# The counting stage of a graph network: source rows as two scaled fp16 parts, one fp16 copy of the counts, and a range test

**Profile.** How to read it: one execution, slowest core, us unless ns; L and a number is a source line. 1 busy time by engine, 2 the same in 40 slices (tenths; PEclk the granted TensorE clock), 3 DMA queues, 4 the chain that set the end, 5 groups by cost and what they waited for, 6 DMA issues and landing times.

```text
span 2433.8 us, 47315 instructions
## 1 busy us (share of the span) xinstructions
PE 2369.9 (97%) x16121; PEld 1981.3 (81%) x16121; DVE 1927.3 (79%) x3252; ACT 1286.1 (53%) x2174; POOL 584.7 (24%) x679
## 2 busy tenths in 40 slices
PE   7999889999999999989999999899999999999997
PEld 5777667877777777766666666799999999999997
DVE  8999966666666666567776775799989898989897
ACT  2333378888888888724444444554343334343433
POOL 5999910000000001044343442000101010101010
PEclk9999989999999999999999999999999999999999
DMA  2111133333333333341242201455464646464643
GB/s 80 48 47 46 34 120 123 123 126 139 132 123 123 124 124 138 131 152 33 75 118 77 76 31 42 119 130 107 93 124 93 123 88 126 92 123 92 126 92 84
DMA packets 416749, 243.11 MB, mean 100 GB/s; under 512 B 333872, under 2 KB 408368, under 8 KB 410320
## 3 DMA queue, kind: packets, MB, share of 16 engines
q1 hardware_dynamic: 408336, 231.40, 34.6%
q10 hardware_dynamic: 7056, 6.43, 0.8%
q0 software_dynamic: 1200, 3.28, 0.5%
HBM read 48.25 MB, written 112.48 MB: 66 GB/s over the span
## 4 chain that ended last, share of the span: by engine, by line
PE 49%; issue 34%; POOL 2%; DMA 1%; SPq 0%; ACT 0%; DVE 0%; POOLq 0%; ACTq 0%
PE b_pagg L1533 24%; PE u_hf L664 10%; PE u_mo L648 7%; PE b_pcounts L1544 6%; POOL d_rstd L1917 2%; PE u_tp L637 2%; PE u_tp L708 0%; DMA u_agg<-agg 0%; DMA e_pair<-in_pairs,e_idx_now 0%; SPq L596 0%; ACT b_counts L1572 0%; ACT b_counts L1573 0%; SPq L169 0%; SPq L173 0%; DMA agg<-b_sums 0%
## 5 line engine op out<-in xcount | busy, mean ns | idle before, releaser
L1943 PE MATMUL d_acc<-d_rows_high,d_weights_high 128*128 128x258 f32 x2401 | 678.7, 283 | 7.4 <-DVE d_weights_low L1799 5.3
L1944 PE MATMUL d_acc<-d_rows_low,d_weights_high 128*128 128x258 f32 x2401 | 677.5, 282 | 0.0
L1945 PE MATMUL d_acc<-d_rows_high,d_weights_low 128*128 128x258 f32 x2401 | 677.0, 282 | 0.0
L1533 PE MATMUL b_pagg<-x_parts,b_counts 128*128 128x512 f32 x2401 | 608.9, 403 | 0.0
L1888 ACT CAST d_weights_high<-d_weights 128x896 fp32r<-128x896 f32 x343 | 323.6, 945 | 480.6 <-PE d_acc L1945 257.2
L1533 PEld LDWEIGHTS b_pagg<-x_parts,b_counts 128*128 128x128 f32 x2401 | 437.9, 189 | 92.4
L1943 PEld LDWEIGHTS d_acc<-d_rows_high,d_weights_high 128*128 128x128 f32 x2401 | 454.1, 189 | 7.9 <-issue 7.9
L1944 PEld LDWEIGHTS d_acc<-d_rows_low,d_weights_high 128*128 128x128 f32 x2401 | 454.1, 189 | 0.0
L1945 PEld LDWEIGHTS d_acc<-d_rows_high,d_weights_low 128*128 128x128 f32 x2401 | 454.0, 189 | 0.0
L1799 DVE TENSOR_TENSOR d_weights_low<-d_weights,d_weights_high 128x896 fp32r<-128x896 f32 x343 | 372.5, 1086 | 46.4 <-ACT d_weights_high L1888 44.9
L1791 DVE SCALAR_TENSOR_TENSOR d_weights<-d_s_exp,d_t_cap,d_counts 128x896 f32<-128x896 f16 (+1 forms) x343 | 392.5, 1145 | 7.6 <-issue 6.2
(11 more groups left out here) (171 smaller groups left out, 2772.3 us busy)
## 6 DMA issues: line engine op xcount, KB each, us to landing
edge_counts<-b_counts SPq DMA_DIRECT2D x49, 1568.0 KB, 5.2
node_table<-u_table SPq DMA_DIRECT2D x7, 903.0 KB, 4.9
qx<-in_x SPq DMA_DIRECT2D x49, 128.0 KB, 2.0
x_table<-x_tile ACTq DMA_DIRECT2D x49, 128.0 KB, 1.7
agg<-b_sums SPq DMA_DIRECT2D x49, 128.0 KB, 4.2
u_x<-x_table SPq DMA_DIRECT2D x7, 896.0 KB, 5.3
u_agg<-agg SPq DMA_DIRECT2D x7, 896.0 KB, 7.4
u_nodes<-in_x SPq DMA_DIRECT2D x7, 896.0 KB, 5.1
```

Source lines behind the costliest of these rows:

```text
L1533: last = nc.tensor.matmul(pagg[:, o, :], ca[:, o, hi, :], x1_parts[:, hi].rearrange("p m d -> p (m d)"), start=(hi == 0), stop=(hi == TILE ...
L1943: nc.tensor.matmul(acc[:, r, 0:HT], a, high[:, t, :], start=(t == 0), stop=False)
L1944: nc.tensor.matmul(acc[:, r, 0:HT], a, low[:, t, :], start=False, stop=False)
L1945: return nc.tensor.matmul(acc[:, r, 0:HT], b, high[:, t, :], start=False, stop=(t == TILES - 1))
```

**Old kernel.**

| | us |
|---|---|
| time, median of 3 runs (2433.0 to 2441.94) | 2437.64 |
| span of the profiled execution | 2433.8 |
| TensorE busy | 2369.9 (97%) |
| VectorE busy | 1927.3 (79%) |
| ScalarE busy | 1286.1 (53%) |
| GpSimd busy | 584.7 (24%) |
| summing products (L1533), share of the chain that ended last | 24% |
| counting products (L1544), share of that chain | 7% |

**Computes.**

```python
Q = (x @ Wq).reshape(N, H, D); K = ...; V = (x @ Wv).reshape(N, H, D)
score = softmax(einsum('nhd,ngd->nhg', Q, K) / sqrt(D), axis=-1)
x1 = einsum('nhg,ngd->nhd', score, V).reshape(N, H * D)
msg = x1[dst] * x1[src]
attn_out = segment_sum(msg, dst, num_segments=N)
...
```

**Modification.** The two parts of `x1` become fp16: the high part is 256 times `x1` rounded, the low part is 256 x 2048 times the remainder. The counts' fp16 copy alone is kept, serves as the sum's weights too, and the fp32r copy goes away. The two halves of the sum are scaled back where they are read out of PSUM. For fp16's range, ScalarE squares each tile of `v` and sums it by row, and VectorE adds to the verdict of the counting path a test of the largest sum against 128 squared. `x1_parts` halves in size, an unused block of the same size as `4 * TILES` tiles takes the room that follows, and the buffers of the line search no longer share memory with `x1_parts`.

```diff
+X1_SCALE = 256.0
+LOW_SCALE = 2048.0
+V_LIMIT = 128.0
...
-        minus = sb("minus_ident", [P, P], F32R)
+        minus = sb("minus_ident", [P, P], F16)
+        v_junk = sb("v_squared", [P, D])
...
-                        nc.scalar.copy(part(1, t), x1_sum[:, s:s + 1, 0:D]).then_inc(low, 1)
+                        nc.scalar.activation(part(1, t), x1_sum[:, s:s + 1, 0:D], ACT.Copy,
+                                             scale=X1_SCALE * LOW_SCALE).then_inc(low, 1)
...
+                    t, q = T - 2, (u - 2) % QUAD
+                    if is_tile(t):
+                        act.wait_ge(v_ready, T - 1)
+                        if not isinstance(T, int) or T >= 3:
+                            act.wait_ge(v_judged, T - 2)
+                        nc.scalar.activation(v_junk[:], v[:, q, :], ACT.Square, accum_out=square_of(t)).then_inc(v_judged, 1)
...
-                        nc.scalar.copy(part(0, t), x1_sum[:, q % 2:q % 2 + 1, 0:D]).then_inc(high, 1)
+                        nc.scalar.activation(part(0, t), x1_sum[:, q % 2:q % 2 + 1, 0:D], ACT.Copy,
+                                             scale=X1_SCALE).then_inc(high, 1)
...
-                nc.vector.tensor_scalar(minus[:], c["ident"][:], -1.0, None, ALU.mult).then_inc(minus_ready, 1)
+                nc.vector.tensor_scalar(minus[:], c["ident"][:], -1.0 / X1_SCALE, None, ALU.mult).then_inc(minus_ready, 1)
...
+                dve.wait_ge(v_judged, TILES)
                 lines["judge"](dve)
...
+        nc.vector.tensor_reduce(v_largest[:], v_squares[:], AX.X, ALU.max).then_inc(v_range, 1)
+        dve.wait_ge(v_range, 1)
+        dve.wait_ge(falls_ready, 2)
+        nc.vector.scalar_tensor_tensor(out=fall[:], in0=v_largest[:], scalar=V_LIMIT * V_LIMIT, in1=fall[:], op0=ALU.is_gt,
+                                       op1=ALU.add).then_inc(falls_ready, 1)
...
-        ca = sb("b_counts", [P, 2, TILES, P], F32R)
         lo1, key1 = sb("b_lo_hot", [P, 2, BATCH, P], BF16), sb("b_key_hot", [P, 2, BATCH, KEYS], BF16)
-        c16 = sb("b_counts_16", [P, 2, TILES, P], F16)
+        sb("b_over_update", [P, 4 * TILES, P])
+        c16 = sb("b_counts", [P, 2, TILES, P], F16)
...
-                    nc.vector.tensor_tensor(sums[:, o, :], pagg[:, o, D:2 * D], sums[:, o, :], ALU.add) \
-                        .then_inc(sums_ready[o], 1)
+                    nc.vector.scalar_tensor_tensor(out=sums[:, o, :], in0=pagg[:, o, D:2 * D], scalar=1.0 / (X1_SCALE * LOW_SCALE),
+                                                   in1=sums[:, o, :], op0=ALU.mult, op1=ALU.add).then_inc(sums_ready[o], 1)
...
-                        last = nc.tensor.matmul(pagg[:, o, :], ca[:, o, hi, :], x1_parts[:, hi].rearrange("p m d -> p (m d)"),
+                        last = nc.tensor.matmul(pagg[:, o, :], c16[:, o, hi, :], x1_parts[:, hi].rearrange("p m d -> p (m d)"),
                                                 start=(hi == 0), stop=(hi == TILES - 1))
...
-                        nc.scalar.copy(ca[:, k, :, rows].rearrange("p t (j w) -> p t j w", w=WINDOW), counted)
                         nc.scalar.copy(c16[:, k, :, rows].rearrange("p t (j w) -> p t j w", w=WINDOW), counted).then_inc(kept, 1)
...
-                        nc.scalar.copy(sums[:, o, :], pagg[:, o, 0:D]).then_inc(half_kept, 1)
+                        nc.scalar.activation(sums[:, o, :], pagg[:, o, 0:D], ACT.Copy, scale=1.0 / X1_SCALE).then_inc(half_kept, 1)
...
-                early.enter_context(nc.sbuf_tensor("x1_parts_of_first_tiles", [P, 10, 2, D], F32))
...
-                    kept_parts.append(memory.sb("x1_parts", [P, TILES, 2, D], F32R))
...
+            parts = memory.sb("x1_parts", [P, TILES, 2, D], F16)
```

More of the change, by code:

```diff
@@ L208, in tile_steps, with attention_rows @@
         step(T, T % QUAD)
-def attention_rows(nc, kit, c, w, x, x1_out, dst, pairs, found, chunk, early, parts_after):
+def attention_rows(nc, kit, c, w, x, x1_out, dst, pairs, found, chunk, parts):
     with ExitStack() as tmp:
@@ L222, in attention_rows @@
         x1_sum = ps("p_x1", [P, 2, 512])
-        lines = find_lines(nc, kit, Kit(nc, tmp, kit.whole), early, c, chunk, dst, pairs, found, x1_sum, raw, parts_after)
-        parts = lines["parts"]
+        v_squares = sb("v_squares", [P, TILES])
+        lines = find_lines(nc, kit, Kit(nc, tmp, kit.whole), c, chunk, dst, pairs, found, x1_sum, raw, v_squares)
         wqkv = sb("wqkv", [P, KC, 3 * D])
@@ L249, in attention_rows @@
         minus_ready, less_high = kit.sem("minus_ident_ready"), kit.sem("x1_less_high")
+        v_judged = kit.sem("v_squares_summed")
         def is_tile(t):
@@ L263, in rows, with square_of @@
             return bass.ds(t * P, P)
+        def square_of(t):
+            return v_squares[:, t:t + 1] if isinstance(t, int) else v_squares[:, bass.ds(t, 1)]
         with nc.Block() as block:
@@ L1171, in load, with find_lines @@
         sp.dma_start_transpose(self.ends[:], found).then_inc(loaded, 16)
-def find_lines(nc, kit, held, tmp, c, chunk, dst, pairs, found, bank, last_bank, parts_after):
+def find_lines(nc, kit, held, c, chunk, dst, pairs, found, bank, last_bank, v_squares):
     def sb(name, shape, dt=F32):
-        return tmp.enter_context(nc.sbuf_tensor(name, shape, dt))
+        return held.sb(name, shape, dt)
     above_i, within_i = sb("e_above_i", [P, LINES], I32), sb("e_within_i", [P, LINES], I32)
@@ L1187, in find_lines @@
     less, onesb = sb("e_less", [P, LINES, P], BF16), sb("e_ones_bf", [P, P], BF16)
-    parts = parts_after()
     d0, d1 = held.sb("e_dst", [P, EPP], I32), held.sb("e_dst_next", [P, EPP], I32)
@@ L1194, in find_lines @@
     ones, bad, verdict = held.sb("e_ones", [P, 1]), held.sb("e_bad", [P, 2]), held.sb("e_verdict", [1, 1])
+    v_largest = held.sb("e_v_largest", [P, 1])
     pc, pn, pf = bank[:, 0, 0:CHUNKS], bank[:, 1, 0:CHUNKS - 1], last_bank[0:1, 0, 0:1]
@@ L1203, in find_lines @@
     nexts_ready, verdict_ready = kit.sem("e_next_lines"), kit.sem("e_verdict_ready")
+    v_range = kit.sem("e_v_range")
     pieces = [(a, min(a + LINES_AT_ONCE, LINES)) for a in range(0, LINES, LINES_AT_ONCE)]
@@ L1291, in judge @@
         dve.wait_ge(bad_ready, 3)
-        dve.wait_ge(falls_ready, 2)
+        dve.wait_ge(falls_ready, 3)
         nc.vector.tensor_tensor(bad[:, 1:2], bad[:, 0:1], fall[:], ALU.add).then_inc(bad_ready, 1)
@@ L1318, in sum_bad @@
         nc.tensor.matmul(pf, bad[:, 1:2], ones[:], start=True, stop=True).then_inc(bad_summed, 1)
-    return {"parts": parts, "load_dst": load_dst, "load_next": load_next, "first_ends": first_ends, "constants": constants,
+    return {"load_dst": load_dst, "load_next": load_next, "first_ends": first_ends, "constants": constants,
             "first_gather": first_gather, "search": search, "first_lines": first_lines, "first_chunk": first_chunk,
@@ L2006, in build @@
             chunk = ChunkEnds(memory, kit)
-            with kit.stage() as k, ExitStack() as early:
-                early.enter_context(nc.sbuf_tensor("x1_parts_of_first_tiles", [P, 10, 2, D], F32))
-                kept_parts = []
-                def parts_after():
-                    early.close()
-                    kept_parts.append(memory.sb("x1_parts", [P, TILES, 2, D], F32R))
-                    return kept_parts[0]
-                attention_rows(nc, k, c, w, a["x"], x1, a["dst"], a["pairs"], found, chunk, early, parts_after)
-            parts = kept_parts[0]
+            parts = memory.sb("x1_parts", [P, TILES, 2, D], F16)
+            with kit.stage() as k:
+                attention_rows(nc, k, c, w, a["x"], x1, a["dst"], a["pairs"], found, chunk, parts)
             with kit.stage(last=True) as k:
```

**Effect.** The kernel now needs 2.3% less time.

The changed kernel takes 2382.29 us (median of 4 runs, 2379.58 to 2383.68) against 2437.07 us (2433.0 to 2441.94, 4 runs) for the kernel before: a ratio of 0.9771, 95% interval 0.9754 to 0.9787. The medians differ by 54.8 us, the profiled spans (2433.8 and 2377.8 us) by 56.0.

A forecast was written before the change was run, and what follows sets the result against it. The prediction took TensorE, never resting in the counting stage, as the bound: 2437.6 - 60 (faster fp16 products) + 1 (range test) = 2379, stated as 2380 us, range 2360 to 2400 us.

The forecast's parts named there:

- one large term: Counting stage: fp16 products of 512 columns take about 0.2175 us instead of 0.2425, saving 60 us over 49 steps.
- the whole gap: Counting stage: fp32r product's 0.029 us beyond one column a cycle at 2.4 GHz, expected to be lost in fp16.
- The dropped cast: Counting stage, ScalarE: removed copy of 0.82 us a batch, 6.6 us a step, claimed off the path; ScalarE merely idles more.
- The square: Attention stage, ScalarE: new work of about 0.4 us a tile, claimed to fit in idle time.
- the forecast's way to end slower: Counting-stage gap stays, nothing saved, and squares delay attention tiles by 20 us: 2458 us; chance of slower 0.04.
- its other half: Counting stage: the gap belongs to long sums whatever the number type, so nothing is saved.
- The range test: End of the attention stage: added test claimed to cost about 1 us.

**Why the prediction was right.**

The forecast was 2380 us (2360 to 2400), from one large term; the kernel took 2382.29 us against 2437.07 us before, ratio 0.9771 (0.9754 to 0.9787).

**The main cause.** TensorE sets the pace of the counting stage, and its summing products of 512 columns follow each other every 0.2158 us in fp16 instead of every 0.2408 us in fp32r. With 49 products a step that is 1.2 us a step, and the whole row of 2,401 sums takes 656.8 us instead of 715.0, 58.2 us less, about 57 of them the products' own. The profiled spans differ by 56.0 us, because the stage begins 1.9 us later in the changed kernel. From 400 to 500 us the granted clock (1.00) and the idle time of TensorE (none) are the same in both.

**What bounds the stage.** The prediction read that TensorE was busy for 100.00 of 100.00 us while ScalarE and VectorE began each pair by waiting for it. That held after the change too: they wait 1.79 and 1.07 us at the start of a pair of 3.31 us. VectorE, whose work did not shrink, went from 68 to 74 us of 100 and still fits.

**The size of the gain.** The prediction compared what bf16 and fp32r products showed beyond one column a cycle at 2.4 GHz (0.002 and 0.029 us), and forecast 0.2175 us for the fp16 product and 60 us in all. Measured were 0.2158 us and 58.2 us. That the two agree so closely is in part luck: 0.213 + 0.002 us would have been 0.2155 and not 0.2175 us, which would have saved 65 us (2374 us in all, still inside the range), and the 0.2425 us that it took for the fp32r product is from the starts of weight loads, 0.0017 us more than from the products' own starts; the two slips cancel. It also took the whole gap for a property of the product. The runs split it: of the 0.30 us that a group of twelve sums saves, about 0.21 us is the streaming of the columns (0.233 us a product without the first spacing, against 0.216), and 0.08 us is one fp32r weight load at the start of the group that fp16 hides. The Trainium skill (page "TensorE: Matmul & The Clock Gate", section "Wait — 56ns, not 53.3ns?") gives N / 2.4 GHz + 2.5 ns for back-to-back products at the full clock, which is 215.8 ns for 512 columns; the fp16 products agree with it, the fp32r products, 240.8 ns on average and 233 ns without the first spacing of a group, do not.

**The dropped cast.** The prediction put it off the path, though it is the larger removal by busy time (326.1 us over the kernel). Two runs show it. With the second cast put back into the changed kernel, the time is 2384.81 us, although ScalarE is then busy for 89.93 of 100 us. With one cast in place of two in the kernel before, ScalarE drops to 44.06 of 100 us and the time stays at 2434.77 us, ratio 0.9992 (0.9983 to 1.0002).

**The attention stage.** The square was forecast at 0.4 us a tile in ScalarE's idle time, from 74 ScalarE instructions in 20.71 us, which are 0.28 us each. It takes 0.43 us and a second instruction of 0.20 us that reads the row sum out, so the term was too small, which cost nothing: ScalarE goes from 20.71 to 25.40 us of 60; the products that sum up the last attention tile start at 302.15 us, against 302.00. So the forecast's way to end slower, 20 us of delayed tiles, did not come about, and neither did its other half, a gap that stays whatever the number type.

**The range test.** It was put at 1 us. In the changed kernel's profile the verdict falls 1.6 us later, but that is something else: the twelve products of the last attention tile span 4.41 us instead of 2.86, as they run at a mean granted clock of 0.61 rather than 1.00, and the verdict waits for them. The kernel before with weights of 64 columns has no test and shows the same slow last tile (4.32 us); there the verdict comes 308.30 - 302.13 = 6.17 us after that tile's products begin, in the changed kernel, with the test, 308.31 - 302.15 = 6.16 us. Where the last tile runs at full clock and the test is there (the second cast put back), the verdict comes 306.91 - 301.93 = 4.98 us after that tile's products begin, against 306.71 - 302.00 = 4.71 before. So the test costs about 0.3 us at full clock and nothing behind a slow last tile; the term was too large by 0.7 us or more.

**What stays open.** Why fp32r columns stream more slowly. It is not a fixed cost of each product or each weight load: made as two halves of 256 columns, the sums take 0.1204 us a half and 715.2 us in all, no more than whole. The weight load shows only once a group: with weights of 64 columns in place of 128 the load is 0.053 us shorter and so is the first spacing of a group, and the mean spacing falls to 0.234 us, a quarter of the way. What is left, 0.233 us a product where 512 columns at 2.4 GHz are 0.213, no run explains.

**What to carry to other kernels.**

Where one engine is busy without a pause and the others wait for it at the start of every round, price a change by that engine's start-to-start spacing alone; here an instruction removed from a waiting engine was worth nothing, though it was 326.1 us of busy time. Where a TensorE-bound stage streams fp32r, its spacing against columns / 2.4 GHz (here 1.13 cycles a column) shows what 16-bit parts can give back: here a tenth of each product, at the same number of products. Look at single starts too: a mean spacing can hide one long spacing at the head of each group, here 0.317 us among 0.233 us.

**What the runs showed of the hardware.**

- fp32r columns stream more slowly than one a cycle. Within a group the products were 0.233 us apart at 512 columns and 0.117 at 256, in both cases about 1.09 cycles a column at 2.4 GHz (1.13 with the first spacing of each group taken in), while fp16 was 0.2158 us at 512 and bf16 0.72/16 = 0.045 us at 98.
- A weight load of 128 x 128 shows 188 ns in fp32r and 98 ns in fp16 and bf16. The Trainium skill ("TensorE: Matmul & The Clock Gate", section "Weight-path perf modes — Fast Weight Load (FWL) and DoubleRow") says that a full 128-column load is made faster unless it is FP32, which agrees. The length of the load matters only where a group of sums begins behind the short bf16 products: there the first spacing was 0.317 us with loads of 188 ns, 0.264 us with 135 ns (64 columns) and 0.215 us with fp16's 98 ns. Inside a group twice as many of the slow loads, behind half the columns each, cost 0.2 us over the whole stage.
- A row sum taken along with a ScalarE activation shows a second instruction of 0.20 us behind the 0.43 us of the activation, 9.9 us over 49 tiles.
- The granted clock fell for single tiles at the end of the attention stage, and for different tiles in different runs: in the kernel before for the last but one (mean 0.60, its twelve products 4.41 us), in the changed one for the last but two (0.61, 4.54 us) and the last (0.61, 4.41 us). Such a mean is part of the tile at 1.2 GHz and part at 2.4. By then the stage's other products are over, and TensorE had waited 2.5 us for GpSimd before each of these slow tiles; but so it had before the last but two of the kernel before, which ran at 1.00. A slow last tile delays the next stage by about 1.5 us. The change is not needed for it: the kernel before with weights of 64 columns, whose attention stage is unchanged, shows it too.
